# Transformer-conv layers on one Trainium2 core: both one-hots made by ACT, denominators summed as columns behind the values, two PSUM areas in the last chunk

## The chip, the cores and the metric

The kernel runs on one core of one Trainium2 chip. The metric is the device time of one execution in microseconds; for the kernel before it was 3714.55 us as the median of three runs (3714.32 to 3724.34). The engines are PE (TensorE), DVE (VectorE), ACT (ScalarE), POOL (GpSimd) and SP (SyncE).

## The reference

Four graph layers over 3125 nodes of 128 features and 50,000 edges sorted by target node. The change is in the fourth, which applies a transformer convolution twice; a layer norm and a ReLU stand before it and a residual sum behind it.

```python
def _transformer_conv(x, src, dst, Wq, bq, Wk, bk, Wv, bv, Ws, bs):
    q = (x @ Wq + bq).reshape(N, HEADS, CH)
    k = (x @ Wk + bk).reshape(N, HEADS, CH)
    v = (x @ Wv + bv).reshape(N, HEADS, CH)
    alpha = (q[dst] * k[src]).sum(-1) / jnp.sqrt(CH)
    amax = jax.ops.segment_max(alpha, dst, num_segments=N)
    ea = jnp.exp(alpha - amax[dst])
    denom = jax.ops.segment_sum(ea, dst, num_segments=N)
    a = ea / jnp.maximum(denom, 1e-16)[dst]
    out = jax.ops.segment_sum(a[:, :, None] * v[src], dst, num_segments=N)
    return out.reshape(N, HEADS * CH) + x @ Ws + bs
h = relu(_transformer_conv(h, src, dst, Wq0, ...))
h = relu(_transformer_conv(h, src, dst, Wq1, ...))
x = x + h
```

HEADS is 4 and CH is 32.

## The kernel before

A first stage (lines 296 to 395) cuts the sorted edges into NS = 416 slots of P = 128 edges, so that the edges of a slot all go to one tile of 128 nodes. It leaves on chip, for each slot, the tile times 128 (tnI), the edge's row in that tile (dlT, in fp16 dl16, and in memory dl_dram), the source rows (i3), and for each group of G = 8 slots a base tile (baseI) and each slot's offset from it (offI). A chain on DVE (do, an object of class Chain) makes these: each operation waits for the one before.

The two transformer-conv layers are calls of l3_layer. A node stage (not changed) computes keys, values, queries and skip terms of all nodes and stores keys and values as rows of 256 floats in tab3. Then l3_edges walks the slots: NB = 4 chunks of GC = 13 groups of 8 slots, 52 groups. Its loop on each engine runs over c = 0 to 4: in chunk c it scores the groups n of chunk c, and sums the groups m of chunk c - 1, one of each in turn. So chunk 0 has scores alone, and in c = 4 (called the last chunk here) the 13 groups of the fourth chunk are summed with nothing beside them.

- POOL (line 1508) gathers for each slot 128 rows of tab3 with an indirect DMA, into one of NROW = 4 row buffers of a group each. Before it fills one again it waits for the scores (s_al) and for the copy of the values (s_vc).
- SP copies the dl values of a group to all partitions (dlb_b).
- DVE one_hot_t (L1622) compares them with the partition number: oht_b, 128 x 1024 in fp32. PE lookup (L1557) multiplies it with the queries, which gives each edge its query in PSUM (banks 0 to 3, two buffers, LOOK).
- DVE scores (L1628, L1630) multiplies keys and queries and sums over each head: ALc. ACT keep_values (L1532) copies the values into one of NVAL = 14 buffers, so that the row buffer comes free.
- When 13 groups are scored, weights(c) finds the segment maximum with scans on DVE (L1658, L1673) and transposes on PE, ACT takes Exp (L1543, L1544), and DVE copies the weights to WTc (L1692), splits them in two fp16 parts, value and rest (EXc, L1695 to L1697), and corrects the seam between chunks (L1699 to L1704).
- For a group m of the sums, DVE weigh multiplies the values by their weights (L1636) and then makes a second one-hot, ohb_b in fp16 (L1641). ACT one_hot_wide (L1526) widens it to fp32, oh_b. PE sums loads the offsets into registers, waits until DVE has emptied the PSUM area (s_fl), zeroes it with matmuls by zeros (L1567, L1569), multiplies oh_b with the values into banks 4 and 5 (L1574, each slot at its offset) and ohb_b with EXc into bank 6 (L1577). DVE flush adds both to the sums in hid (L1647) and to EXacc (L1649).
- DVE does in each step: weigh(m), flush(m - 1), one_hot_t(n + 1), scores(n). In chunks 1 to 4 it first loads the 13 base registers (L1713).
- combine (L1768 to L1778) adds the two parts of the denominators, divides, and adds the skip term. The results go to memory behind the second layer.

## Time and profile before

| | us |
|---|---|
| median of three runs | 3714.55 (3714.32 to 3724.34) |
| the profiled execution | 3718.12 |
| its span | 3716.3 |
| PE busy | 1764.1 (47%) |
| DVE busy | 2037.3 (55%) |
| ACT busy | 819.6 (22%) |
| POOL busy | 2182.8 (59%) |
| table loads of ACT in the two layers | one (L1543), 1.28 |

The profile is one execution, seen by the hardware profiler; times are in us from the span's start. The two transformer-conv layers reach from 2371 us to the end. Busy shares are means over stages with different limits, so they are read by stage below. In rows, "idle before" tells how long an engine had nothing to do ahead of a group and what ended that; "issue" is time in which it waited for nothing that the profile shows.

### The profile page before, as it was taken

The page shows a single profiled execution, that of the slowest core. Times are in us where ns is not written, and L with a number is a line of the kernel's source. Part 1 is how long each engine was busy: PE and PEld are TensorE (multiplying, and loading weights), DVE is VectorE, ACT ScalarE, POOL GpSimd, SP SyncE. Part 2 cuts the span into 40 slices and gives each one's busy share as a digit, 9 for nine tenths or more (in the row PEclk, how much of TensorE's full clock was granted, in tenths as well). Part 3 has the DMA queues.
Part 4 walks back from the last instruction along what each step waited for, and adds up shares of the span by engine and source line. Part 5 has one row for each costly group of instructions (what it writes and reads, how often), then busy time and mean ns, then how long its engine had stood idle before and what let it go on. Part 6 is the DMA issues. An engine that isn't in the chain of part 4 may idle for free. (4 is left out here: it accounts for less than half of the span.)

```text
span 3716.3 us, 37764 instructions
## 1 busy us (share of the span) xinstructions
PE 1764.1 (47%) x10383; PEld 1470.4 (40%) x10384; DVE 2037.3 (55%) x4588; ACT 819.6 (22%) x1248; POOL 2182.8 (59%) x2250
## 2 busy tenths in 40 slices
PE   2335555222764566564333333535555453455554
PEld 1234444121762344443333333335455433345543
DVE  7563222788766666665111111537767663567767
ACT  1003333111322666662000000111121101112111
POOL 0677777000650677775677775377777307777760
PEclk8555555555887787776656565767787776778777
DMA  2545554000553222221211112344444114444430
GB/s 62 142 126 140 126 127 124 12 0 23 148 152 93 82 53 53 53 53 39 63 53 53 53 53 41 109 129 124 118 129 122 49 52 132 125 120 125 124 101 18
DMA packets 220822, 325.15 MB, mean 87 GB/s; under 512 B 39469, under 2 KB 146214, under 8 KB 220656
## 3 DMA queue, kind: packets, MB, share of 16 engines
q0 software_dynamic: 80192, 192.68, 20.2%
q1 hardware_dynamic: 132975, 116.72, 10.9%
q10 hardware_dynamic: 7488, 13.63, 1.3%
q8 instruction: 92, 1.51, 0.2%
q14 instruction: 75, 0.61, 0.1%
HBM read 271.66 MB, written 52.02 MB: 87 GB/s over the span
## 5 line engine op out<-in xcount | busy, mean ns | idle before, releaser
L1508 POOL DMA_INDIRECT A<-tab,i x832 | 844.1, 1015 | 465.8 <-issue 252.4
L1303 POOL DMA_INDIRECT A<-tab,A x832 | 791.4, 951 | 410.1 <-issue 253.1
L1336 PE MATMUL ps<-A 128*128 128x128 f32 x1664 | 367.8, 410 | 541.0 <-DMA A<-tab,A 536.5
L1336 PEld LDWEIGHTS ps<-A 128*128 128x128 f32 x1664 | 340.3, 312 | 576.5 <-issue 576.5
L653 POOL DMA_INDIRECT A<-tab,A x416 | 421.2, 1013 | 201.4 <-issue 126.5
L1557 PE MATMUL ps<-A 128*128 x1664 | 268.3, 328 | 184.9 <-DVE A L1622 159.1
L1628 DVE TENSOR_TENSOR A<-A,ps 128x1024 f32<-128x1024 f32 x104 | 126.8, 1219 | 377.9 <-DMA A<-tab,i 377.0
L1358 DVE TENSOR_SCALAR A<-iota_row,A 128x128 f32<-128x128 f32 x416 | 87.5, 297 | 435.5 <-PE ps L1336 422.7
L1557 PEld LDWEIGHTS ps<-A 128*128 128x128 f32 x1664 | 248.6, 237 | 195.0 <-issue 194.8
L1574 PE MATMUL ps<-A 128*128 128x128 f32 x1664 | 283.8, 341 | 49.0 <-ACT A L1526 30.2
L1574 PEld LDWEIGHTS ps<-A 128*128 128x128 f32 x1664 | 265.0, 250 | 69.0 <-issue 61.3
L596 ACT ACTIVATE A<-A 125x416 f16<-125x416 f16 x400 | 222.1, 629 | 214.3 <-DVEq L820 189.1
L1532 ACT ACTIVATE A<-A 128x1024 f32<-128x1024 f32 x104 | 109.6, 1054 | 563.5 <-DMA A<-tab,i 563.5
L701 PEld LDWEIGHTS ps<-A 128*128 128x128 f32 x832 | 186.9, 332 | 114.8 <-issue 114.4
L701 PE MATMUL ps<-A 128*128 x832 | 182.1, 382 | 102.7 <-DVE A L735 102.5
L1358 DVE TENSOR_SCALAR A<-iota_row,dlT 128x128 f32<-128x128 f32 x416 | 126.9, 305 | 177.3 <-PE ps L1340 149.2
L1526 ACT ACTIVATE A<-A 128x1024 f32<-128x1024 f16 x104 | 109.9, 1057 | 451.9 <-DVE A L1641 451.9
L880 POOL CAST SM<-A 128x104 f16 x52 | 28.9, 555 | 300.7 <-PEq L905 264.6
L1567 PE MATMUL ps<-zeros 128*128 128x512 bf16 x208 | 78.2, 465 | 255.2 <-DVE SM L1649 255.2
L601 ACT ACTIVATE A<-A,ones 125x416 f16<-125x416 f16 x292 | 160.7, 628 | 150.2 <-PE ps L608 150.0
L742 DVE COPY A<-ps 128x96 f32<-128x96 f32 x52 | 13.4, 258 | 312.0 <-DMA A<-tab,A 312.0
L608 PE MATMUL ps<-hid 125*128 125x416 f16 x216 | 81.4, 549 | 176.6 <-DVE hid L589 176.6
(372 smaller groups left out, 3349.3 us busy)
## 6 DMA issues: line engine op xcount, KB each, us to landing
spill<-A SPq DMA_DIRECT2D x52, 512.0 KB, 3.3
A<-spill SPq DMA_DIRECT2D x52, 512.0 KB, 3.9
A<-dl_dram SPq DMA_DIRECT2D x104, 256.0 KB
A<-tab,A POOLq DMA_INDIRECT x1248, 2.6
A<-dl_dram ACTq DMA_DIRECT2D x52, 256.0 KB, 3.5
A<-tab,i POOLq DMA_INDIRECT x832
A<-tab SPq DMA_DIRECT2D x3, 1600.0 KB, 13.1
tab<-A SPq DMA_DIRECT2D x5, 768.0 KB, 8.0
```

Source lines behind the costliest of these rows:

```text
L596: a.activation(mid[k][0:EP, :], iota_ns[0:EP, :], ACT.Abs, bias=phi[:, e:e + 1], scale=-1.0).then_inc(signal, 1)
L601: a.activation(buf[k][0:EP, LW:LN], mid[k][0:EP, :], ACT.Relu, bias=ones[0:EP, 0:1], scale=-1.0).then_inc(signal, 1)
L653: g.indirect_dma_start(out=rows_b[n % 4][:, k, :], out_offset=None, in_=tab0, in_offset=bass.IndirectOffsetOnAxis(ap=i0[:, s:s + 1], axis= ...
L701: last = pe.matmul(ps[:, n % 2, k * ADS_N:(k + 1) * ADS_N], oht_b[n % 2][:, k * P:(k + 1) * P], NDA[:, ds(tiles[k] >> 2, ADS_N)], start=Tr ...
L1303: g.indirect_dma_start(out=rows_b[n % 4][:, k, :], out_offset=None, in_=table, in_offset=bass.IndirectOffsetOnAxis(ap=idx[:, s:s + 1], axis=0)
L1336: last = pe.matmul(psf[:, ds(tiles[k], P)], oh_b[n % 2][:, k * P:(k + 1) * P], rows_b[n % 4][:, k, :], start=False, stop=False, skip_group ...
L1358: ins = v.tensor_scalar(oh_b[n % 2][:, k * P:(k + 1) * P], iota_row[:, :], loc[:, s:s + 1], None, ALU.is_equal)
L1508: g.indirect_dma_start(out=rows_b[n % NROW][:, k, :], out_offset=None, in_=tab3, in_offset=bass.IndirectOffsetOnAxis(ap=i3[:, s:s + 1], ax ...
L1526: a.activation(oh_b[m % 2], ohb_b[m % 2].rearrange("p k n -> p (k n)"), ACT.Copy).then_inc(s_oh, 1)
L1557: last = pe.matmul(LOOK[n % 2][:, k * P:(k + 1) * P], oht_b[n % 2][:, k * P:(k + 1) * P], QSf[:, ds(tiles[k] * 2, D)], start=True, stop=True)
L1574: pe.matmul(SUMP[:, ds(offs[k], P)], oh_b[m % 2][:, k * P:(k + 1) * P], val_b[m % NVAL][:, k * P:(k + 1) * P], start=False, stop=False, sk ...
L1628: v.tensor_tensor(k_part, k_part, LOOK[n % 2].rearrange("p (k d) -> p k d", k=G), ALU.mult).then_inc(s_prod, 1)
```

## The change

- one_hot_t goes from DVE to ACT, as Abs(p - dl) in place in dlb_b and then Relu(1 - that). ACT does it before the other work of its step.
- The second one-hot is made by ACT as well: eight Abs over 128 columns each (iota16 minus the slot's column of dlT, into gap_b) and one Relu over all 1024 into oh_b. DVE's L1641 and ACT's widening copy go. ACT waits for the weights of the chunk once (s_w), not for a DVE one-hot of each group.
- Values are held in buffers of 132 columns a slot: 128 values and 4 weights, which ACT copies behind them. One matmul of 132 columns for each slot sums both. The fp16 parts of the weights, the eight matmuls of 8 columns and the second part of EXacc go.
- The PSUM area is three banks of three tiles of 132 columns (a window of WIN = 9 tiles in place of 8). Offsets are computed in the first stage to fit, with six more DVE operations on one row.
- In the last chunk groups take two such areas in turn, banks 4 to 6 and 0 to 2, and PE waits for the flush of the group before the last one.
- flush adds 9 tiles of 128 and 9 of 4 columns. weights has three DVE operations less, combine two.

```diff
--- before.py
+++ after.py
@@ -52,6 +52,8 @@
 KL0, KL1 = 3, 6
+VW = D + H
+WIN = 9
...
                 do(v.tensor_scalar(tnI[:, :], ps[0:1, 5, 0:NS], float(P), None, ALU.mult))
-                do(v.tensor_scalar(tb, ps[0:1, 5, 0:NS].rearrange("a (g k) -> a g k", k=G)[:, :, 0], float(NT - G), float(P), ALU.min, ALU.mult))
+                do(v.tensor_scalar(tb, ps[0:1, 5, 0:NS].rearrange("a (g k) -> a g k", k=G)[:, :, 0], float(NT - WIN), float(P), ALU.min, ALU.mult))
                 do(v.tensor_copy(baseI[:, :], tb))
                 do(v.tensor_copy(tf, tnI[:, :]))
                 do(v.tensor_tensor(tf.rearrange("a (g k) -> a g k", k=G), tf.rearrange("a (g k) -> a g k", k=G),
                                    bc(tb.unsqueeze(2), [1, NS // G, G]), ALU.subtract))
+                do(v.tensor_scalar(tf, tf, VW / P, None, ALU.mult))
+                for e in (3, 6):
+                    do(v.tensor_scalar(tg, tf, float(VW * e), 512.0 - 3 * VW, ALU.is_ge, ALU.mult))
+                    do(v.tensor_tensor(tf, tf, tg, ALU.add) if e == 6 else v.tensor_copy(th, tg))
+                do(v.tensor_tensor(tf, tf, th, ALU.add))
                 do(v.tensor_copy(offI[:, :], tf))
...
-        val_b = ([A2[:, 1024 * k:1024 * (k + 1)] for k in range(6)] + [A3[:, 1024 * k:1024 * (k + 1)] for k in range(4)]
-                 + [A2[:, 12800 + 1024 * k:12800 + 1024 * (k + 1)] for k in range(3)] + [A4[:, 0:1024]])
-        oh_b = [A4[:, 1024 * k:1024 * (k + 1)] for k in (1, 2)]
-        ohb_b = [A4[:, 3072 + 512 * k:3584 + 512 * k].bitcast(F16).rearrange("p (k n) -> p k n", k=G) for k in range(2)]
-        dlb_b = [A4[:, 4096 + 512 * k:4608 + 512 * k].bitcast(BF16) for k in range(2)]
-        Xc = A3[0:RB, 4096:4608]
-        Yc, Mc = A4[0:RB, 5120:5632], A4[0:RB, 5632:6144]
-        ALc, WTc = A4[:, 6144:6144 + RB * H], A4[:, 6560:6560 + RB * H]
-        EXc = A4[:, 6976:6976 + RB * H].bitcast(F16).rearrange("p (s w) -> p s w", w=2 * H)
+        GV = G * VW
+        val_b = ([A2[:, GV * k:GV * (k + 1)] for k in range(6)] + [A3[:, GV * k:GV * (k + 1)] for k in range(4)]
+                 + [A2[:, 12800 + GV * k:12800 + GV * (k + 1)] for k in range(3)] + [A4[:, 0:GV]])
+        val_b = [b.rearrange("p (k w) -> p k w", k=G) for b in val_b]
+        oh_b = [A4[:, GV + 1024 * k:GV + 1024 * (k + 1)] for k in range(2)]
+        gap_b = A4[:, 3104:3616].bitcast(F16)
+        dlb_b = [A4[:, 3616 + 512 * k:4128 + 512 * k].bitcast(BF16) for k in range(2)]
+        Yc, Mc = A4[0:RB, 4640:5152], A4[0:RB, 5152:5664]
+        ALc, WTc = A4[:, 5664:5664 + RB * H], A4[:, 6080:6080 + RB * H]
+        Xc = A3[0:RB, 4224:4736]
         CCf = SM[0:H, 0:NS + 1]
         CIf, CIb = SM[0:RB, 424:428], SM[0:RB, 428:432]
         EDG = SM[0:RB, 432:436]
-        EXacc = SM[:, 512:512 + NT * 2 * H]
+        EXacc = SM[:, 512:512 + NT * H]
         FAC, DIF = SM[:, 716:720], SM[0:1, 720:724]
         ROW0 = SM[0:1, 724:852]
         CCb = SM[0:H, 852:852 + RB + 1]
         LOOK = [ps[:, 2 * h:2 * h + 2, :].rearrange("p a n -> p (a n)") for h in range(2)]
-        SUMP = ps[:, 4:6, :].rearrange("p a n -> p (a n)")
-        XPO, SCR = 6, 7
+        SUMB = [ps[:, b:b + 3, :] for b in (4, 0)]
+        SCR = 7
 
...
+
+            def window(m):
+
+                return SUMB[m % 2 if m >= (NB - 1) * GC else 0]
...
                 @block.scalar
                 def _(a):
+                    def one_hot_t(n):
+                        a.wait_ge(s_dl[n % 2], 16 * (n // 2 + 1))
+                        a.activation(dlb_b[n % 2], dlb_b[n % 2], ACT.Abs, bias=iota_p[:, 0:1], scale=-1.0).then_inc(s_ab, 1)
+                        a.wait_ge(s_ab, n + 1)
+                        if n >= 2:
+                            a.wait_ge(s_look, n - 1)
+                        a.activation(oht_b[n % 2], dlb_b[n % 2], ACT.Relu, bias=ones[:, 0:1], scale=-1.0).then_inc(s_oht, 1)
+
                     def one_hot_wide(m):
-                        a.wait_ge(s_ohb, m + 1)
+                        if m % GC == 0:
+                            a.wait_ge(s_w, m // GC + 1)
+                        a.activation(val_b[m % NVAL][:, :, D:VW],
+                                     WTc[:, (m % GC) * G * H:(m % GC + 1) * G * H].rearrange("p (k h) -> p k h", k=G),
+                                     ACT.Copy).then_inc(s_wc, 1)
+                        if m:
+                            a.wait_ge(s_oh, m)
+                        for k in range(G):
+                            ins = a.activation(gap_b[:, k * P:(k + 1) * P], iota16[:, :], ACT.Abs,
+                                               bias=dlT[:, m * G + k:m * G + k + 1], scale=-1.0)
+                        ins.then_inc(s_gap, 1)
+                        a.wait_ge(s_gap, m + 1)
                         if m >= 2:
                             a.wait_ge(s_sum, m - 1)
-                        a.activation(oh_b[m % 2], ohb_b[m % 2].rearrange("p k n -> p (k n)"), ACT.Copy).then_inc(s_oh, 1)
+                        a.activation(oh_b[m % 2], gap_b, ACT.Relu, bias=ones[:, 0:1], scale=-1.0).then_inc(s_oh, 1)
 
                     def keep_values(n):
                         a.wait_ge(s_rows[n % NROW], 16 * G * (n // NROW + 1))
                         if n >= NVAL:
                             a.wait_ge(s_sum, n - NVAL + 1)
-                        a.activation(val_b[n % NVAL].rearrange("p (k d) -> p k d", k=G), rows_b[n % NROW][:, :, D:2 * D],
-                                     ACT.Copy).then_inc(s_vc, 1)
-
+                        a.activation(val_b[n % NVAL][:, :, 0:D], rows_b[n % NROW][:, :, D:2 * D], ACT.Copy).then_inc(s_vc, 1)
+
+                    one_hot_t(0)
                     for c in range(NB + 1):
                         for j in range(GC):
+                            if c < NB and c * GC + j + 1 < NG:
+                                one_hot_t(c * GC + j + 1)
                             if c:
                                 one_hot_wide((c - 1) * GC + j)
...
                     def sums(m):
                         pe.load(tile_regs[G:2 * G], offI[0:1, m * G:(m + 1) * G])
-                        offs = [pe.snap(r, min_val=0, max_val=(G - 1) * P) for r in tile_regs[G:2 * G]]
+                        offs = [pe.snap(r, min_val=0, max_val=1024 + 2 * VW) for r in tile_regs[G:2 * G]]
+                        sw = window(m)
                         if m:
-                            pe.wait_ge(s_fl, m)
-                        for b in range(2):
-                            pe.matmul(ps[:, 4 + b, :], zeros[:, 0:64].bitcast(BF16), zeros[:, 0:256].bitcast(BF16),
+                            pe.wait_ge(s_fl, m - 1 if m > (NB - 1) * GC else m)
+                        for b in range(3):
+                            pe.matmul(sw[:, b, 0:3 * VW], zeros[:, 0:64].bitcast(BF16), zeros[:, 0:3 * VW // 2].bitcast(BF16),
                                       start=True, stop=False, skip_group_check=True)
-                        pe.matmul(ps[:, XPO, 0:2 * H * G], zeros[:, 0:64].bitcast(BF16), zeros[:, 0:H * G].bitcast(BF16),
-                                  start=True, stop=False, skip_group_check=True)
                         pe.wait_ge(s_oh, m + 1)
                         pe.wait_ge(s_wt, m + 1)
+                        pe.wait_ge(s_wc, m + 1)
+                        flat = sw.rearrange("p a n -> p (a n)")
                         for k in range(G):
-                            pe.matmul(SUMP[:, ds(offs[k], P)], oh_b[m % 2][:, k * P:(k + 1) * P],
-                                      val_b[m % NVAL][:, k * P:(k + 1) * P], start=False, stop=False, skip_group_check=True)
-                        for k in range(G):
-                            last = pe.matmul(ps[:, XPO, ds(offs[k] >> 4, 2 * H)], ohb_b[m % 2][:, k, :],
-                                             EXc[:, (m % GC) * G + k, :], start=False, stop=False, skip_group_check=True)
+                            last = pe.matmul(flat[:, ds(offs[k], VW)], oh_b[m % 2][:, k * P:(k + 1) * P],
+                                             val_b[m % NVAL][:, k, :], start=False, stop=False, skip_group_check=True)
                         last.then_inc(s_sum, 1)
...
-                    def one_hot_t(n):
-                        v.wait_ge(s_dl[n % 2], 16 * (n // 2 + 1))
-                        if n >= 2:
-                            v.wait_ge(s_look, n - 1)
-                        v.tensor_scalar(oht_b[n % 2], dlb_b[n % 2], iota_p[:, 0:1], None, ALU.is_equal).then_inc(s_oht, 1)
...
                     def weigh(m):
-                        vq = val_b[m % NVAL].rearrange("p (q c) -> p q c", c=C)
+                        vq = val_b[m % NVAL][:, :, 0:D].rearrange("p k (h c) -> p k h c", c=C)
+                        wq = WTc[:, (m % GC) * G * H:(m % GC + 1) * G * H].rearrange("p (k h) -> p k h", k=G)
                         v.wait_ge(s_vc, m + 1)
-                        v.tensor_tensor(vq, vq, bc(WTc[:, (m % GC) * G * H:(m % GC + 1) * G * H].unsqueeze(2), [P, G * H, C]),
-                                        ALU.mult).then_inc(s_wt, 1)
-                        if m >= 2:
-                            v.wait_ge(s_sum, m - 1)
-                            v.wait_ge(s_oh, m - 1)
-                        v.tensor_tensor(ohb_b[m % 2], bc(iota16[:, :].unsqueeze(1), [P, G, P]),
-                                        bc(dl16[:, m * G:(m + 1) * G].unsqueeze(2), [P, G, P]), ALU.is_equal).then_inc(s_ohb, 1)
+                        v.tensor_tensor(vq, vq, bc(wq.unsqueeze(3), [P, G, H, C]), ALU.mult).then_inc(s_wt, 1)
 
                     def flush(m, base):
                         v.wait_ge(s_sum, m + 1)
-                        acc = hf[:, ds(base, G * P)]
-                        v.tensor_tensor(acc, acc, SUMP, ALU.add)
-                        ex = EXacc[:, ds(base >> 4, G * 2 * H)]
-                        v.tensor_tensor(ex, ex, ps[:, XPO, 0:G * 2 * H], ALU.add).then_inc(s_fl, 1)
+                        sums = window(m)[:, :, 0:3 * VW].rearrange("p a (t w) -> p a t w", t=3)
+                        acc = hf[:, ds(base, WIN * P)].rearrange("p (a t w) -> p a t w", a=3, t=3)
+                        v.tensor_tensor(acc, acc, sums[:, :, :, 0:D], ALU.add)
+                        ex = EXacc[:, ds(base >> 5, WIN * H)].rearrange("p (a t w) -> p a t w", a=3, t=3)
+                        v.tensor_tensor(ex, ex, sums[:, :, :, D:VW], ALU.add).then_inc(s_fl, 1)
                         v.wait_ge(s_fl, m + 1)
...
                         do(ins)
-                        wt = heads_of(WTc)
-                        do(v.tensor_copy(EXc[:, :, 0:H], wt))
-                        do(v.tensor_tensor(heads_of(ALc), wt, EXc[:, :, 0:H], ALU.subtract))
-                        do(v.tensor_scalar(EXc[:, :, H:2 * H], heads_of(ALc), PARTS, None, ALU.mult))
                         if c:
                             do(v.tensor_scalar(FAC, ps[:, SCR, RB * H:RB * H + H], 1.0, None, ALU.add))
                             t0 = v.snap(seam_regs[c], min_val=0, max_val=(NT - 1) * P)
                             acc = hf[:, ds(t0, P)].rearrange("p (h c) -> p h c", c=C)
                             do(v.tensor_tensor(acc, acc, bc(FAC.unsqueeze(2), [P, H, C]), ALU.mult))
-                            ex = EXacc[:, ds(t0 >> 4, 2 * H)].rearrange("p (a h) -> p a h", a=2)
-                            do(v.tensor_tensor(ex, ex, bc(FAC.unsqueeze(1), [P, 2, H]), ALU.mult))
+                            ex = EXacc[:, ds(t0 >> 5, H)]
+                            do(v.tensor_tensor(ex, ex, FAC, ALU.mult))
+                        v.nop().then_inc(s_w, 1)
...
                     do(v.memset(CCb[:, RB:RB + 1], -BIG))
-                    one_hot_t(0)
                     for c in range(NB + 1):
                         if c:
                             v.load(base_regs, baseI[0:1, (c - 1) * GC:c * GC])
-                            bases = [v.snap(r, min_val=0, max_val=(NT - G) * P) for r in base_regs]
+                            bases = [v.snap(r, min_val=0, max_val=(NT - WIN) * P) for r in base_regs]
                         for j in range(GC):
                             m, n = (c - 1) * GC + j, c * GC + j
                             if c:
@@ -1719,8 +1736,6 @@
                                 if j:
                                     flush(m - 1, bases[j - 1])
                             if c < NB:
-                                if n + 1 < NG:
-                                    one_hot_t(n + 1)
                                 scores(n)
...
             def combine(v, do):
 
-                den = DEN.rearrange("p (t h) -> p t h", h=H)
-                parts = EXacc.rearrange("p (t w) -> p t w", w=2 * H)
-                do(v.tensor_scalar(den, parts[:, :, H:2 * H], 1.0 / PARTS, None, ALU.mult))
-                do(v.tensor_tensor(den, den, parts[:, :, 0:H], ALU.add))
-                do(v.tensor_scalar(DEN, DEN, 1e-16, None, ALU.max))
+                do(v.tensor_scalar(DEN, EXacc, 1e-16, None, ALU.max))
                 do(v.reciprocal(DEN, DEN))
```

## Rows read from the trace of the kernel before

**Rows 1.** Groups, second layer: shapes, count, busy us, mean ns, idle before.

```profile
L1508 POOL DMA_INDIRECT A<-tab,i x416 | 422.2, 1015 | 267.1 <-POOLq L475 140.6 <-issue 126.2 <-ACT A L1532 0.3
...
L1641 DVE TENSOR_TENSOR A<-iota,dl 128x1024 f16<-128x1024 f16 x52 | 63.3, 1218 | 0.0
```

**Rows 2.** The gather line, both layers: minimum, median, maximum.

```profile
L1508 POOL DMA_INDIRECT A<-tab,i x832: 942/949/2001, 2371.2 to 3607.9; - x167
```

**Rows 3.** Timeline: start us, duration us, engine, line, idle before.

```profile
3325.84 1.22 DVE L1636 TENSOR_TENSOR A<-A 128x1024 f32<-128x1024 f32 x1
3325.89 1.99 POOL L1508 DMA_INDIRECT A<-tab,i  x1 [0.30 <-issue]
```

**Rows 4.** Timeline: first and last of the 69 gathers begun inside L1636.

```profile
2525.17 1.50 POOL L1508 DMA_INDIRECT A<-tab,i  x1 [0.30 <-issue]
...
3604.11 1.00 POOL L1508 DMA_INDIRECT A<-tab,i  x1 [0.30 <-issue]
```

**Rows 5.** Timeline: first and last of four gathers begun inside L1641.

```profile
2638.35 1.97 POOL L1508 DMA_INDIRECT A<-tab,i  x1 [0.30 <-issue]
...
3564.38 1.96 POOL L1508 DMA_INDIRECT A<-tab,i  x1 [0.30 <-issue]
```

**Rows 6.** Groups: the gathers of chunk 0, second layer.

```profile
L1508 POOL DMA_INDIRECT A<-tab,i x103 | 99.2, 963 | 171.7 <-POOLq L475 140.6 <-issue 31.1
```

**Rows 7.** ACT groups, whole span.

```profile
L596 ACT ACTIVATE A<-A 125x416 f16<-125x416 f16 x400 | 222.1, 629 | 214.3 <-DVEq L820 189.1 <-DMA A<-sort_dram 22.5
...
L1526 ACT ACTIVATE A<-A 128x1024 f32<-128x1024 f16 x104 | 109.9, 1057 | 451.9 <-DVE A L1641 451.9
...
L448 ACT ACTIVATE hid<-x,SM 128x128 f32<-128x128 f32 x100 | 39.7, 480 | 2.9 <-DVEq L444 2.9
...
L1543 ACT ACTIVATE A<-A 104x512 f32<-104x512 f32 x8 | 5.0, 629 | 103.7 <-DVE SM L1683 103.7
```

**Rows 8.** Timeline: three Abs of 416 columns in a row.

```profile
454.20 1.70 ACT L596 ACTIVATE A<-A 125x416 f16<-125x416 f16 x3
```

**Rows 9.** Timeline: DVE begins on the last group's landed rows, second layer.

```profile
3611.09 1.22 DVE L1628 TENSOR_TENSOR A<-A,ps 128x1024 f32<-128x1024 f32 x1 [4.39 <-DMA A<-tab,i]
```

**Rows 10.** Timeline: DVE at the end of the last weights, second layer.

```profile
3628.84 0.38 DVE L1695 CAST A<-A 128x416 f16<-128x416 f32 x1
...
3630.29 0.16 DVE L1699 TENSOR_SCALAR SM<-ps 128x4 f32<-128x4 f32 x1
...
3634.68 1.22 DVE L1636 TENSOR_TENSOR A<-A 128x1024 f32<-128x1024 f32 x1 [3.44 <-issue]
```

**Rows 11.** Timeline: the last chunk, PE and DVE.

```profile
3638.28 3.65 PE L1574 MATMUL ps<-A 128*128 128x128 f32 x16 [9.39 <-DVE A L1636]
...
3643.67 0.61 PE L1567 MATMUL ps<-zeros 128*128 128x512 bf16 x2 [1.56 <-DVE SM L1649]
...
3646.51 1.22 DVE L1647 TENSOR_TENSOR hid<-hid,ps 128x1024 f32 x1 [0.49 <-PE ps L1577]
...
3650.74 1.22 DVE L1647 TENSOR_TENSOR hid<-hid,ps 128x1024 f32 x1 [0.49 <-PE ps L1577]
```

**Rows 12.** Timeline: DVE begins the combination, second layer.

```profile
3694.75 0.26 DVE L1768 TENSOR_SCALAR SM<-SM 128x100 f32<-128x100 f32 x1
...
3696.39 3.49 DVE L1773 TENSOR_TENSOR hid<-hid,SM 128x3200 f32<-128x3200 f32 x1
```

**Rows 13.** Timeline and stretch, first layer: last chunk begins and ends.

```profile
2945.38 1.23 DVE L1636 TENSOR_TENSOR A<-A 128x1024 f32<-128x1024 f32 x1 [3.44 <-issue]
...
3011.97 3.49 DVE L1773 TENSOR_TENSOR hid<-hid,SM 128x3200 f32<-128x3200 f32 x1
```

**Rows 14.** Stretch: us, PE, PEld, DVE, ACT, POOL busy (count), granted clock.

```profile
2943.00:3003.00 60.00, 36.55 (x305) 32.12 (x306) 45.47 (x48) 12.95 (x13) 0.00 (x0) 0.81 0.01 1
```

**Rows 15.** Timeline: DVE in the first stage, around the change.

```profile
53.02 0.37 DVE L368 CAST A<-tnI 1x416 f32<-1x416 int32 x1
53.42 0.58 DVE L369 TENSOR_TENSOR A<-A 1x416 f32<-1x416 f32 x1
```

8 lines of the change are left out of this document (4 added, 4 removed).

## The prediction

> **What bounds the kernel now.** I began with the page's busy shares: no engine is above 60% of the span, so an average decides nothing, and I went by stages. The change touches the two transformer-conv layers (from 2371 us to the end) and six small operations in the first stage. Next I read the waits of POOL over the second layer. It makes 416 gathers, one for each 128 edges, and before them its idle time was "issue", 126.2 us or 0.3 each, beside the wait for the layer's beginning and 0.3 us for ACT [rows 1]: it had a free buffer practically always. A gather takes 1015 ns in the mean and 949 in the median [rows 1, 2], so POOL sets the pace: 1.25 us for one that nothing disturbs, some 10.4 us for a group of eight. The reader should see two different regions. While POOL gathers, work saved on DVE is worth nothing by itself. From the last gather on, the weights of the last chunk and then 13 groups of sums stand alone on the path, and only there does shorter work shorten the layer.
>
> There is one way in which DVE reaches POOL. The timeline has a gather of 1.99 us that began 0.05 us after DVE began the multiplication on L1636 [rows 3]; it ends 0.95 us after the point 1.09 us into that operation. Over both layers 69 gathers began inside L1636, and they overran the median by 36.2 us in all; the first and the last are shown [rows 4]. Four began inside L1641, the one-hot that the change takes away from DVE, and took 1.96 to 1.97 us, so 1.01 us more each [rows 5].
>
> **1. One-hots leave DVE, gathers are held up less.** The four hits on L1641 go: 4 x 1.01 = 4.0 us. L1622, the other one-hot, holds gathers up for shorter times. In chunk 0, where DVE runs neither L1636 nor L1641 in steady work, a gather takes 963 ns [rows 6] against the median of 949, so 14 x 104 = 1.5 us a layer, 3.0 in all. Together 7.0 us. L1636 stays, and it starts at the same distance behind the landing of a group's rows, since landing, product, reduction and L1636 follow each other as before; so I leave its 36.2 us alone. The bounds of this term are 0 (the freed gathers run into L1636 instead) and 7.0 + 36.2 (none is hit any more).
>
> Most L1641 operations cost POOL nothing, although DVE reads two SBUF operands in 52 of them a layer, 1.2 us each [rows 1]. The Trainium skill (SBUF — State Buffer, section "SBUF: two separate sides") describes the pair of ports that DVE and GpSimd share as an exclusive lock, held for the whole instruction. If every L1641 held POOL up for its length, 104 x 1.2 = 125 us would come free; the trace has four hits, since a gather that L1636 has held up is usually still running through L1641.
>
> **2. ACT gets the one-hots: is it fast enough?** The form of the new operation is in the trace. Abs of iota minus a column, in fp16, takes 629 ns for 416 columns [rows 7]; three in a row take 1.70 us, so the pitch is (1.70 - 0.63) / 2 = 0.53 [rows 8]. Without a bias column L1526 takes 1057 ns for 1024 columns and L1543 629 for 512 [rows 7]: 428 / 512 = 0.836 ns a column and 0.20 us fixed. The 416 with a bias leave 0.28 fixed. So 128 columns with a bias take 0.39 us at a pitch of 0.29. A group in the last chunk is then: a copy of 32 columns (pitch 0.14, hidden in the wait for the Relu before it), eight Abs 7 x 0.29 + 0.39 = 2.42, Relu over 1024 with a bias column 1.13, two waits for its own results and one for PE 0.12: a cycle of 3.67 us. The bounds of the Abs pitch: 0.20 (no bias column) and 0.385, from L448 with 480 ns for 128 columns and two pointer operands [rows 7]; I take the value by the same form. While POOL gathers, ACT has besides this Abs and Relu over 1024 (2.3) and the copy of the values (1.06), 7.1 us in 10.4. It trails at a chunk's start, priced here at the last one: the rows land at 3611.1 [rows 9] and the weights end at 3629.8 (below), 18.7 later; the values of the first new group leave their buffer 3.8 + 1.06, some 5 us, after that. POOL wants this buffer back four groups after its last gather, which began at 3607.9 [rows 2]: 3607.9 + 1.25 + 4 x 10.4 = 3650.8, 39.7 after the landing. Some 15 us are spare, and every later group gains 3.3. On ACT the copy of the values is queued behind both one-hots; who waits for it is POOL alone, and it has those 15 us. The transfers of SP wait for the first one-hot as before. I cost all this at nothing.
>
> **3. The weights lose three operations.** L1695 begins at 3628.84 and L1699, the next one kept, at 3630.29 [rows 10]: 1.45 us a layer on the path. In chunks 0 to 2 POOL covers the same saving.
>
> **4. The last chunk.** Before, DVE waited 3.44 us on loading 13 registers before the first L1636 [rows 10], and ACT could not begin until L1641 behind it. After, ACT waits for the weights alone and makes its first one-hot during that load. Before, one PSUM area forced zeroing, matmuls and flush into a row: a group costs 3650.74 - 3646.51 = 4.23 us [rows 11], of which PE has 2.84 (3643.67 to 3646.51) and DVE 1.4. With two areas PE and DVE overlap. PE then needs under 2.84 (eight matmuls of 8 columns go, the eight large grow from 128 to 132 columns), DVE one multiplication 1.13, a flush of 1152 columns 1.35 and a small one 0.2, 2.7; ACT with 3.67 is late last. Worked through for the second layer: the weights end at 3634.68 - 3.44 - 1.45 = 3629.8. The first Relu ends at 3633.6 and the thirteenth at 3633.6 + 12 x 3.67 = 3677.6. The first multiplication ends at 3634.45 and PE's slow first group (3.65 us [rows 11]) is made good within two groups. Matmuls and their signal 2.2, flush 1.5, and the combination's first operations 1.1 (the two that go, L1768 and the next, were 0.6 [rows 12]) give 3682.4, where L1773 began at 3696.39: 14.0 us.
>
> The first layer took longer for the same work: from 2945.38 - 3.44 to 3011.97 are 70.0 us [rows 13] against 65.1, because the granted clock was 0.81 in its last chunk [rows 14]. If it ran as above it would gain 18.9. I allow 1.1 for a cold stretch of PE that ACT does not cover: 17.8.
>
> **5. Added in the first stage:** six operations on one row of 416. L368 began 0.40 us before its successor and took 0.37, L369 took 0.58 [rows 15]. Four of the short kind and two of the long at a pitch of 0.62 make 2.9 us. They are in a serial chain on DVE at the stage's end, so all of it is paid.
>
> **Sum:** -14.0 - 17.8 - 7.0 + 2.9 = -35.9 us. The profiled execution took 3718.12 us for a span of 3716.3, 3.6 above the median of 3714.55; both shift alike, so the forecast is 3714.55 - 35.9 = 3679 us for the median (3682 for an execution like the profiled one).
>
> **The rivals.** (a) A short Abs is dearer, as with two pointers: pitch 0.385, cycle 4.42, 13 x 0.75 x 2 = 20 us less gain: 3698. For it speaks that nothing in the trace shows 128 columns with one pointer. Chance 0.10. (b) The short Abs costs the same as the long one, pitch 0.53: the cycle is 5.58, and 13 x 1.91 x 2 = 50 us come back: 3729, slower. This mechanism in the last chunk, ACT in DVE's and PE's place, decides above a pitch of 0.46 (36 us over 26 groups is 1.38 a group, 0.17 an Abs). Against it: time falls with columns in all groups of this kind [rows 7]. Chance 0.03. (c) TensorE stays at its lower level of 1.2 GHz in the last chunk. At that level the first group's matmuls took 3.65 [rows 11]; with its zeroing and 132 columns PE would need 4.7 a group and set the cycle, 1.0 x 13 x 2 = 26 us less gain less the 1.1 allowed: 3704. It was at that level for part of the first layer's last chunk [rows 14], but at 3.67 a group PE rests less than at 4.23. Chance 0.07. (d) ACT reloads its table for each change between Abs or Relu and Exp. A load takes 1.28 us and the two layers have one now (the table of times above); four Exp stretches a layer would make 16, of which two a layer are on the path in the last weights and the others covered: 4 x 1.28 = 5 us, 3684. The Trainium skill (ScalarE: Activation LUTs, section "Table sets: the hidden batching unit") says that relu, copy and abs are in every set; by it (d) cannot happen, and the trace agrees so far as L596 shows no load of its own. Chance 0.03. (e) L1636 hits a gather's start each time: 78 x 1.05 = 82 us in place of 36, 3725, as before. Nothing moves it. Chance 0.03. (f) POOL does wait for ACT at the chunk starts. Each us at the six starts costs 6; a stall of 6 us there would give 3715, of 8 us 3727 and slower. It takes ACT 20 us later than reckoned. Chance 0.03.
>
> **How the numbers follow.** The forecast keeps 0.71. Its own bounds (Abs pitch down to 0.20, where DVE and PE take over at about 2.8 a group and give 22 us more, and L1636's 36) reach down; I hold neither for likely and take 3660 as the low end. The high end takes in (a) and (d) and most of (c): 3703. A measurement of this kernel can tell about 0.3% from no change, that is 11 us. Faster by more than that is below 3703.4: forecast, (a), (d) and half of (c), 0.88. Within: the rest of (c), (e), half of (f) and a share for what I have not seen, 0.07. Slower: (b), half of (f), 0.05.
>
> **What would show it.** The last chunk's flushes stand 3.7 us apart in both layers and ACT has no idle time there; the Abs groups show a mean of 0.39. POOL's waits stay "issue" in all but a few of 416, and its mean gather falls from 1015 to about 1006 ns. Between the last landing and the last chunk the weights are 1.45 shorter. The prediction is wrong if flushes are more than 4.2 apart, if POOL shows waits for ACT, or if the gathers' mean moves by more than 20 ns either way.

## The result, and the profile after

The kernel after takes 3660.27 us (median; 3658.31 to 3663.14) against 3714.86 (3714.32 to 3724.34) for the kernel before on the same chip: a ratio of 0.9847, 95% interval 0.9832 to 0.9863, 54.6 us faster. The forecast was 35.9 us. The profiled executions, 3718.12 and 3663.14 us, differ by 55.0, and the two traces divide that as follows. "Gathers" is the time from the start of a layer's first gather to that of its last; "last chunk" is from there to the start of the multiplication by the inverse sums (L1773 before, L1784 after).

| stretch | before | after | change | forecast |
|---|---|---|---|---|
| up to the first conv gather | 2371.2 | 2377.5 | +6.3 | +2.9 |
| first layer, gathers | 547.5 | 533.3 | -14.2 | -3.5 |
| first layer, last chunk | 93.3 | 74.8 | -18.5 | -17.8 |
| between the layers | 48.2 | 46.9 | -1.4 | 0 |
| second layer, gathers | 547.7 | 534.4 | -13.3 | -3.5 |
| second layer, last chunk | 88.5 | 74.6 | -13.8 | -14.0 |

The last chunks and the first stage came as worked out. Of the missing 19 us, 20.5 lie in the gathers. The groups of the kernel after, whole span (columns as in [rows 1]):

```profile
L1520 POOL DMA_INDIRECT A<-tab,i x832 | 816.8, 982 | 444.7 <-issue 252.8 <-POOLq L483 191.9
...
L1551 ACT ACTIVATE A<-iota,dlT 128x128 f16<-128x128 f16 x832 | 253.0, 386 | 0.0
L1557 ACT ACTIVATE A<-A,ones 128x1024 f32<-128x1024 f16 x104 | 119.3, 1147 | 3.4
L1545 ACT ACTIVATE A<-A 128x32 f32<-128x32 f32 x104 | 22.2, 214 | 15.2 <-DVEq L1722 15.2
```

The gather line answers to [rows 1, 2]: its median is 946 ns where it was 949, but its mean is 982 for 1015, and 27.3 us of POOL's work are gone (844.1 to 816.8), within 0.2 of the two "gathers" rows of the table (-27.5). The short Abs costs 386 ns, as reckoned (0.39). POOL's waits in the second layer name no engine's work, only the layer's beginning:

```profile
POOL A L1520 <- issue: 126.4, 415, 0.3
POOL A L1520 <- POOLq L483: 120.7, 1, 120.7
```

The timeline of the last chunk, second layer, at its beginning:

```profile
3588.81 0.23 ACT L1545 ACTIVATE A<-A 128x32 f32<-128x32 f32 x1 [3.87 <-DVEq L1722]
3588.94 2.43 ACT L1551 ACTIVATE A<-iota,dlT 128x128 f16<-128x128 f16 x8
3591.40 1.15 ACT L1557 ACTIVATE A<-A,ones 128x1024 f32<-128x1024 f16 x1
3592.24 2.36 DVE L1662 TENSOR_TENSOR A<-A 128x1024 f32<-128x1024 f32 x2 [3.53 <-issue]
...
3593.67 3.88 PE L1608 MATMUL ps<-A 128*128 128x132 f32 x16 [5.77 <-DVE A L1662]
```

and at its end, which answers to [rows 11, 12]:

```profile
3631.49 1.35 DVE L1668 TENSOR_TENSOR hid<-hid,ps 128x1152 f32 x1 [0.94 <-PE ps L1608]
3631.66 1.15 ACT L1557 ACTIVATE A<-A,ones 128x1024 f32<-128x1024 f16 x1
...
3635.16 1.35 DVE L1668 TENSOR_TENSOR hid<-hid,ps 128x1152 f32 x1 [0.95 <-PE ps L1608]
3635.32 1.15 ACT L1557 ACTIVATE A<-A,ones 128x1024 f32<-128x1024 f16 x1
...
3641.43 3.49 DVE L1784 TENSOR_TENSOR hid<-hid,SM 128x3200 f32<-128x3200 f32 x1
```

The flushes stand 3.67 us apart where L1647 stood 4.24 apart, with ACT's Relus at the same distance. ACT makes its first one-hot (3588.94 to 3592.6) while DVE spends 3.53 us on loading registers. The stretch of the last chunk shows ACT busy for 39.11 of 44 us (its last Relu ends at 3636.47, so of the 39.5 us up to there it rests for 0.4) and the clock at 0.98 (columns as in [rows 14]):

```profile
3597.00:3641.00 44.00, 31.50 (x231) 25.95 (x230) 32.84 (x39) 39.11 (x107) 0.00 (x0) 0.98 0.00 1
```

**Where the gathers' time went.** I took what each of the 832 gathers takes above 0.949 us and put it to the DVE operation in which it began. Before, that was 54.6 us, after, 27.2. By operation: 36.2 us (69 gathers) in the multiplication by the weights fell to 21.7 (66); 4.0 in the wide one-hot, and 4.0 in the reduction, L1622 and the flush's operations, fell to 0; the scans hold most of the rest (10.9 and 8.0). Some 2 us more are the 3 ns by which the undisturbed gather is shorter; no run shows why. So the largest share, 14.5 us, came from an operation that the change left alone. What moved is where it stands. One group of the kernel before in steady work, and one of the kernel after. Before:

```profile
3405.61 0.32 SPq L1517 DMA_DIRECT2D A<-dl_dram  x1
```

```profile
3406.02 0.95 POOL L1508 DMA_INDIRECT A<-tab,i  x1 [0.30 <-issue]
...
3409.51 1.22 DVE L1628 TENSOR_TENSOR A<-A,ps 128x1024 f32<-128x1024 f32 x1 [3.93 <-DMA A<-tab,i]
...
3411.90 1.22 DVE L1636 TENSOR_TENSOR A<-A 128x1024 f32<-128x1024 f32 x1
3412.30 1.65 POOL L1508 DMA_INDIRECT A<-tab,i  x1 [0.30 <-issue]
```

After (the first row is SP's issue of dl):

```profile
3366.65 0.32 SPq L1529 DMA_DIRECT2D A<-dl_dram  x1
```

```profile
3370.68 0.95 POOL L1520 DMA_INDIRECT A<-tab,i  x1 [0.30 <-issue]
...
3373.55 1.22 DVE L1653 TENSOR_TENSOR A<-A,ps 128x1024 f32<-128x1024 f32 x1 [5.13 <-DMA A<-tab,i]
...
3375.94 1.22 DVE L1662 TENSOR_TENSOR A<-A 128x1024 f32<-128x1024 f32 x1
...
3376.94 1.04 POOL L1520 DMA_INDIRECT A<-tab,i  x1 [0.30 <-issue]
```

Read three distances. SP issues the 256 KB of dl 3.9 us before the product before, 6.9 us before it after: SP waits for the one-hot that frees the buffer, and ACT makes it earlier than DVE's L1622 did. The product begins 2.54 us behind the end of the group's last gather (3406.97) before, 1.92 after (3371.63); over the groups of chunks 1 to 3 whose product waited for the rows (52 and 61 of 78) the medians are 2.65 and 1.93. And from the start of the multiplication to the start of the next gather it is 0.40 before, 1.00 after (medians 0.65 and 0.99). A gather begun 0.40 into it took 1.65, one begun 1.00 into it 1.04: both end 0.95 us behind the point some 1.09 us into the operation, as in [rows 3]. So the later in the operation a gather begins, the less it is held. This holds for all gathers begun in the first 1.09 us of the multiplication beside gathers, 71 before and 70 after: each takes 0.949 us and 1.09 less its distance, within 0.02 us, but for one in each kernel that began within 0.02 us of the multiplication and was not held.

The traces also show that it is the transfer that moves the landing. Before, the last packet of dl is done behind the end of the group's last gather in 46 of the 52 groups, and their rows land at a median of 2.69 us; in the other 6 it is done by then, and they land at 1.90. After, it is done by then in 55 of 61 groups, which land at 1.92; the 6 others land at 2.74.

### The profile page after: what moved, and what is told of

Same layout as the page of the kernel before. It is cut to its first block and busy times, and to the rows that moved or that the text cites. A ratio compares the mean times of both kernels' runs of the same rounds, so it can differ in the third digit from the quotient of the medians.

```text
span 3661.3 us, 36088 instructions
## 1 busy us (share of the span) xinstructions
PE 1765.9 (48%) x9551; PEld 1462.5 (40%) x9552; DVE 1845.3 (50%) x4358; ACT 1313.9 (36%) x2392; POOL 2151.2 (59%) x2250
## 5 line engine op out<-in xcount | busy, mean ns | idle before, releaser
L1520 POOL DMA_INDIRECT A<-tab,i x832 | 816.8, 982 | 444.7 <-issue 252.8
L1344 PE MATMUL ps<-A 128*128 128x128 f32 x1664 | 365.0, 408 | 545.6 <-DMA A<-tab,A 541.3
L1344 PEld LDWEIGHTS ps<-A 128*128 128x128 f32 x1664 | 337.9, 310 | 581.1 <-issue 581.1
L661 POOL DMA_INDIRECT A<-tab,A x416 | 422.2, 1015 | 206.6 <-issue 126.5
L1608 PE MATMUL ps<-A 128*128 128x132 f32 x1664 | 298.0, 351 | 124.6 <-ACT A L1557 102.4
L1590 PE MATMUL ps<-A 128*128 x1664 | 279.5, 338 | 154.6 <-ACT A L1540 153.9
L1608 PEld LDWEIGHTS ps<-A 128*128 128x128 f32 x1664 | 275.6, 255 | 167.7 <-issue 167.2
L1590 PEld LDWEIGHTS ps<-A 128*128 128x128 f32 x1664 | 267.0, 252 | 166.4 <-issue 164.7
L1551 ACT ACTIVATE A<-iota,dlT 128x128 f16<-128x128 f16 x832 | 253.0, 386 | 0.0
L709 PEld LDWEIGHTS ps<-A 128*128 128x128 f32 x832 | 186.9, 332 | 114.3 <-issue 114.0
L709 PE MATMUL ps<-A 128*128 x832 | 182.0, 382 | 102.2 <-DVE A L743 101.6
```

The lines of the kernel that those rows point to most:

```text
L661: g.indirect_dma_start(out=rows_b[n % 4][:, k, :], out_offset=None, in_=tab0, in_offset=bass.IndirectOffsetOnAxis(ap=i0[:, s:s + 1], axis= ...
L709: last = pe.matmul(ps[:, n % 2, k * ADS_N:(k + 1) * ADS_N], oht_b[n % 2][:, k * P:(k + 1) * P], NDA[:, ds(tiles[k] >> 2, ADS_N)], start=Tr ...
L1344: last = pe.matmul(psf[:, ds(tiles[k], P)], oh_b[n % 2][:, k * P:(k + 1) * P], rows_b[n % 4][:, k, :], start=False, stop=False, skip_group ...
L1520: g.indirect_dma_start(out=rows_b[n % NROW][:, k, :], out_offset=None, in_=tab3, in_offset=bass.IndirectOffsetOnAxis(ap=i3[:, s:s + 1], ax ...
L1551: ins = a.activation(gap_b[:, k * P:(k + 1) * P], iota16[:, :], ACT.Abs, bias=dlT[:, m * G + k:m * G + k + 1], scale=-1.0)
L1590: last = pe.matmul(LOOK[n % 2][:, k * P:(k + 1) * P], oht_b[n % 2][:, k * P:(k + 1) * P], QSf[:, ds(tiles[k] * 2, D)], start=True, stop=True)
```

## The experiments

Each ratio is to the kernel before on the same chip, which took 3715.6 us (the runs on the transfer, the later multiplication, the first one-hot and the single area), 3715.8 (the one-hot moved ahead, the second operation and the last one) and 3720.7 (no multiplication).

**Undo only the earlier transfer of dl.**

```diff
@@ sync loop of the kernel after, ahead of the dl transfer of group n
+                        if n >= 16:
+                            sp.wait_ge(s_gap, n - 15)
```

> The changed kernel, with SP issuing each group's dl transfer (256 KB) later: behind the eight Abs of the wide one-hot, some 4 us before the next group's rows have landed, where the kernel before had it (4.0 us before, against 6.9 in the changed kernel). Theory A (the transfer collides with the last gather of a group, its rows land 2.6 us behind the gather's end in place of 1.9, and the value multiplication starts at another phase of the gathers): landing back to 2.6, gathers' mean from 982 back to about 1005 ns, time 3660 + 832 x 0.023 = 3679 us. Theory B (only the two DVE one-hots themselves held gathers up): 982 and 3660, within 3.

3674.37 us (3672.51 to 3676.45), ratio 0.9891 (0.9875 to 0.9908): 14.1 us slower than the kernel after, and the intervals don't touch. The gathers take 833.3 us, 16.6 more. The row of the issue, and the timeline:

```profile
3366.55 0.32 SPq L1531 DMA_DIRECT2D A<-dl_dram  x1
```

```profile
3368.07 0.95 POOL L1520 DMA_INDIRECT A<-tab,i  x1 [0.30 <-issue]
...
3371.42 1.22 DVE L1655 TENSOR_TENSOR A<-A,ps 128x1024 f32<-128x1024 f32 x1 [5.59 <-DMA A<-tab,i]
...
3373.81 1.22 DVE L1664 TENSOR_TENSOR A<-A 128x1024 f32<-128x1024 f32 x1
3374.33 1.52 POOL L1520 DMA_INDIRECT A<-tab,i  x1 [0.30 <-issue]
```

Issued 4.9 us before the product, the transfer makes the rows land 2.32 us behind the last gather (median) in place of 1.93; here the gather then begins 0.52 into the multiplication and takes 1.52. The time put to the multiplication goes from 21.7 back to 35.9 us (72 gathers), before it was 36.2. DVE's work, ACT's and the last chunks (41.2 us for twelve flushes) are as in the kernel after. One wait on SP thus takes back the 20.5 us that the forecast had not counted, but for some 4.

**Move the multiplication and not the transfer.**

```diff
@@ vector loop of the kernel after, ahead of weigh(m)
+                                if c < NB:
+                                    v.memset(A4[:, 6500:7140], 0.0)
```

> The changed kernel, with a memset of 640 columns on DVE (0.65 us) ahead of each value multiplication while POOL gathers. Theory A: a gather now begins 0.35 us into the multiplication where it began 1.0 us in, and is held 0.7 us in place of 0.08; over some 60 of the 78 multiplications this is 40 us, so gathers' mean about 1030 ns and time 3700 us. Theory B: DVE has some 4 us of idle time in each group, nothing waits: 3660, within 3.

3707.12 us (3704.16 to 3708.99), ratio 0.9979 (0.9969 to 0.9988): 46.8 us slower than after. The landing is as early as in the kernel after (1.94), but the multiplication stands at a median of 0.31 before a gather's start in 64 of the 78 steps (46.5 us of holds), and the gathers take 863.1 us, mean 1037 ns, more than in the kernel before. Part of this comes of the two operations together: 14 gathers, begun inside the memset or up to 0.1 us ahead of it, are held through it and the multiplication behind it.

```profile
3208.67 2.58 POOL L1520 DMA_INDIRECT A<-tab,i  x1 [0.30 <-issue]
3208.77 0.59 DVE L1736 MEMSET A<- 128x640 f32 x1
...
3209.28 1.16 DVE L1662 TENSOR_TENSOR A<-A 128x1024 f32<-128x1024 f32 x1
```

So an early landing alone is worth nothing; it is worth what it does to the distance.

**Early landing with DVE's one-hot still in the way**: the kernel before, the one-hot of the next group ahead of the multiplication.

```diff
@@ vector loop of the kernel before
+                            if c < NB and n + 1 < NG:
+                                one_hot_t(n + 1)
                             if c:
                                 weigh(m)
...
-                                if n + 1 < NG:
-                                    one_hot_t(n + 1)
                                 scores(n)
```

> The kernel before, with the first one-hot made on DVE ahead of the value multiplication in each step, not behind the flush. Nothing moves to ACT. The dl transfer then goes out some 7 us before the next landing, so by theory A the rows land 1.9 us behind the last gather; but the multiplication starts 0.7 us later behind the scores, 1.9 + 2.4 + 0.7 = 5.0 us behind that gather as in the kernel before (2.6 + 2.4). If the phase of the multiplication alone sets how long gathers are held, the mean stays near 1015 ns and the time near 3715. If early landing itself were the gain, 3695.

3728.12 us (3723.87 to 3735.09), ratio 1.0039 (1.0027 to 1.0050): slower than before. The landing came early here too (1.95), yet the multiplication, pushed back by the one-hot, stands 0.51 before a gather; 33.2 us are put to it (62 gathers), some 3 less than before. But 16 gathers begin in the first 0.1 us of the wide one-hot right behind it, where they lose 1.02 each, 16.3 us (4 gathers and 4.0 us before), and another 14.4 us go to the reduction and the one-hot ahead of the multiplication, whose gathers are held through what follows (4.0 before). So it came 13 us above the 3715 of the theory of the distance and 33 above the other: the theory was right on the multiplication and left out its neighbours.

**The first one-hot alone on ACT**, the rest as before.

```diff
@@ kernel before: one_hot_t leaves the vector block; scalar block:
+                    def one_hot_t(n):
+                        a.wait_ge(s_dl[n % 2], 16 * (n // 2 + 1))
+                        a.activation(dlb_b[n % 2], dlb_b[n % 2], ACT.Abs, bias=iota_p[:, 0:1], scale=-1.0).then_inc(s_ab, 1)
...
+                            if c < NB and c * GC + j + 1 < NG:
+                                one_hot_t(c * GC + j + 1)
```

> The kernel before, with the first one-hot alone moved to ACT as in the change. Theory A: the dl transfer goes out early, rows land after 1.9 us, 1.0 us phase: gathers lose 4.0 (L1622) and about 15 (L1636) us: 3715 - 19 to 24 = 3691 to 3696. Theory B: 4 us, 3711. In the last chunk nothing changes: 4.24 us between flushes.

3701.0 us (3696.36 to 3702.19), ratio 0.9959 (0.9945 to 0.9973), 14.6 us below the 3715.6 us of the kernel before on that chip. The gathers take 826.6 us, 17.5 less than before; landing 1.94, distance 0.96. So this part carries some two thirds of the gathers' gain without any other. It was less than expected: the multiplication still holds 28.4 us of gathers where the kernel after has 21.7, and the wide one-hot, which stays on DVE here, 3.1 (3 gathers). The median distance hides the difference in the multiplication: 18 gathers begin less than 0.2 us into it, and by the rule of 1.09 less the distance are held 17.7 us, where the kernel after has 11 and 11.2 us. Why more of them fall there is open.

**A second DVE operation behind the multiplication**, an unused one-hot of the size that the change removed.

```diff
@@ vector loop of the kernel after, behind weigh(m)
+                                if c < NB:
+                                    v.tensor_tensor(A4[:, 6500:7012].bitcast(F16).rearrange("p (k n) -> p k n", k=G),
+                                                    bc(iota16[:, :].unsqueeze(1), [P, G, P]),
+                                                    bc(dl16[:, m * G:(m + 1) * G].unsqueeze(2), [P, G, P]), ALU.is_equal)
```

> The changed kernel, with the one-hot that it took from DVE (two SBUF operands, 1024 columns) put back behind each value multiplication while POOL gathers, its result unused. Theory A: it costs what its own hits cost, 4 to 5 us, and nothing else: 3665. Rival (L1641 was what held gathers up through the phases behind it): 3675 to 3680.

3663.9 us (3662.29 to 3664.53), ratio 0.9859 (0.9842 to 0.9875). The 3.6 us over the kernel after are within what the two intervals allow; the gathers' busy time, 819.7 us, is 2.9 up. By the trace 7 gathers began at the start of this operation and lost 7.2 us, a little over 1.0 each, as the four of [rows 5] did; in return the multiplication's holds fell from 21.7 to 16.6 us. So an operation of 1.22 us with two SBUF operands, 78 times beside gathers, costs some 3 us net in this place. The rival, 3675 to 3680, is out.

**No multiplication beside the gathers.** This kernel leaves the multiplication of the values by the weights out for all groups but those of the last chunk; DVE only signals.

```diff
@@ weigh(m) of the kernel after
-                        v.tensor_tensor(vq, vq, bc(wq.unsqueeze(3), [P, G, H, C]), ALU.mult).then_inc(s_wt, 1)
+                        if m < (NB - 1) * GC:
+                            v.nop().then_inc(s_wt, 1)
+                        else:
+                            v.tensor_tensor(vq, vq, bc(wq.unsqueeze(3), [P, G, H, C]), ALU.mult).then_inc(s_wt, 1)
```

> The changed kernel without the value multiplication in the 39 groups of each layer that run beside gathers (the sums there are of unweighted values; this part of the computation is left out), the last chunk as it was. It measures what the multiplication still costs POOL. Theory A: 66 gathers begin inside it and overrun by 21.7 us in all, so gathers' mean 982 - 26 = 956 ns and time 3660 - 22 = 3638. Rival (its holds are made good elsewhere, or other DVE work holds gathers instead): 3650 or more.

3644.77 us (3642.33 to 3646.36), ratio 0.9795 (0.9779 to 0.9811), 15.5 us under the kernel after, or 19 by the two ratios (0.0052 x 3720.7, the time of the kernel before on this chip); the gathers take 797.1 us, mean 958, 19.7 less. The first expectation had 22 us and 3638, its rival 3650 or more; the time lies between, the gathers by the first. These 19.7 us are what the multiplication's hold is still worth there, and the floor for moving it about.

**One PSUM area in the last chunk.**

```diff
@@ kernel after
-                return SUMB[m % 2 if m >= (NB - 1) * GC else 0]
+                return SUMB[0]
...
-                            pe.wait_ge(s_fl, m - 1 if m > (NB - 1) * GC else m)
+                            pe.wait_ge(s_fl, m)
```

> The changed kernel with one PSUM area in the last chunk too. If PE and DVE in a row come to zeroing 0.5, matmuls 2.1, signal 0.2, flush 1.55: 4.3 us a group against 3.66 set by ACT, so 26 x 0.65 = 17 us more: 3677. Rival (ACT alone sets the last chunk): 3660.

3682.94 us (3680.53 to 3683.11), ratio 0.9914 (0.9898 to 0.9931), 22.7 us slower than after. The gathers stay at 816.9 us. Twelve flushes take 49.7 and 51.5 us in the two layers for 41.2; two of them stand 4.13 apart:

```profile
3617.34 1.35 DVE L1668 TENSOR_TENSOR hid<-hid,ps 128x1152 f32 x1 [1.77 <-PE ps L1608]
...
3618.85 0.68 PE L1601 MATMUL ps<-zeros 128*128 128x396 bf16 x3 [2.01 <-DVE SM L1670]
...
3619.36 1.96 PE L1608 MATMUL ps<-A 128*128 128x132 f32 x16
...
3621.47 1.35 DVE L1668 TENSOR_TENSOR hid<-hid,ps 128x1152 f32 x1 [1.42 <-PE ps L1608]
```

Zeroing waits for the flush, the flush for the sums: the row of the kernel before is back, and the second area is worth 8.5 + 10.3 = 19 us by the flushes, most of the 24.8 us by which twelve flushes became shorter (56.1 and 51.1 before, 41.2 twice after).

**Taking ACT off the last chunk's path.** Since ACT's 3.67 us set the pace there, some of its work can be made ahead: the Abs sets of six of the last thirteen groups and two Relus during the last weights, into free buffers, and DVE's 13 registers loaded ahead of the last scores.

```diff
@@ kernel after, scalar block (gaps: eight Abs of one group; ones_of: its Relu)
+                        if c == NB - 1:
+                            a.wait_ge(s_al, NG - 2)
+                            for m in range(M0 + 1, M0 + 6):
+                                gaps(m)
...
@@ vector block, ahead of the last scores of a chunk
+                            if c < NB and j == GC - 1:
+                                regs = base_regs[GC * (c % 2):GC * (c % 2 + 1)]
+                                v.load(regs, baseI[0:1, c * GC:(c + 1) * GC])
```

> The changed kernel, with six of the last chunk's thirteen sets of Abs made by ACT while it would wait for the last weights, two of its Relu too, and DVE's 13 base registers loaded ahead of the last scores. If ACT (3.66 us a group) and the register load (3.4) set the last chunk: its first flush comes about 4 us sooner, the flushes follow at 2.8 to 3.7, and the layer ends 8 to 12 us sooner: 3660 - 16 to 24 = 3636 to 3644. If PE or DVE set it: 3653, the load alone.

3637.24 us (3634.24 to 3642.70), ratio 0.9791 (0.9774 to 0.9808): 23.0 us under the kernel after and 78 under the kernel before, the fastest that computes everything. From the last gather to the combination it takes 64.4 and 64.1 us for 74.8 and 74.6. The Abs stand in the gap of the last weights, and there is no stall of DVE ahead of the first multiplication. The edit makes both changes at once, and the trace divides their 10.4 us a layer: 7.1 by the flushes' pace, which is ACT's part, and 3.3 up to the first flush, where the register load and ACT's early work are not told apart:

```profile
3559.68 7.10 ACT L1562 ACTIVATE A<-iota,dlT 128x128 f16<-128x128 f16 x24
...
3573.07 2.36 DVE L1699 TENSOR_TENSOR A<-A 128x1024 f32<-128x1024 f32 x2
...
3578.53 1.35 DVE L1705 TENSOR_TENSOR hid<-hid,ps 128x1152 f32 x1 [3.09 <-PE ps L1645]
...
3581.16 1.35 DVE L1705 TENSOR_TENSOR hid<-hid,ps 128x1152 f32 x1
```

The flushes are 2.84 us apart in the mean (34.05 for twelve), and it is DVE and PE that are busy (31.7 and 30.8 of 36 us), ACT 25.0:

```profile
3578.00:3614.00 36.00, 30.82 (x230) 25.40 (x229) 31.70 (x37) 25.02 (x62) 0.00 (x0) 0.99 0.00 1
```

## Why the prediction was right and wrong

**The direction and the last chunk** (part 4, and part 3 ahead of it): right. Forecast 14.0 and 17.8, measured 13.8 and 18.5. The steps hold one by one: the first one-hot made under DVE's register load, a cycle of 3.67 (measured 3.66 to 3.67), ACT late last and never idle, twelve flushes in 41.2 us in both layers. ACT's price from the long Abs, less 288 columns at the slope of the others, was 0.39 and 2.42 for eight; the rows show 0.386 and 2.43. The one-area run shows that the second area, and not the shorter DVE list, makes most of the cycle's gain; the last run, where the flushes' pace falls from 3.43 to 2.84 us in the mean of twelve with ACT's work made ahead, shows that ACT was what set it.

**The first stage** (part 5): 2.9 reckoned, 2.8 measured; L374 begins at 54.75 and the last added operation ends at 57.54.

```profile
54.75 0.36 DVE L374 TENSOR_SCALAR A<-A 1x416 f32<-1x416 f32 x1
...
56.96 0.58 DVE L378 TENSOR_TENSOR A<-A 1x416 f32<-1x416 f32 x1
```

The other 3.5 us ahead of the first conv gather belong to no operation of the change: in the seven runs with these six operations that gather begins between 2372.9 and 2378.2, in the three without them at 2371.2, 2371.4 and 2376.1.

**The rivals.** (a) and (b) fall with 386 ns. (c) falls with a granted clock of 0.96 in the first layer's last chunk (2940 to 2980 us) and 0.98 in the second's, and both layers take the same 41.2 us for twelve flushes; PE's first group took 3.88 and was made good. (d): the table is loaded once, as before. (f): POOL waited for no ACT. (e), L1636 hitting every time, had the right mechanism and the wrong sign: something does move it. One sum of the chances is a little off: "Within" adds the rest of (c), (e) and half of (f) to 0.08, not 0.07, before any share for the unseen; nothing hangs on it. Part 2's trail of ACT behind POOL cost nothing, as said.

**The step that failed** is in part 1: "it starts at the same distance behind the landing of a group's rows, since landing, product, reduction and L1636 follow each other as before; so I leave its 36.2 us alone". The distance behind the landing did stay (2.39 us in both groups shown). But POOL's gathers don't start by the landing, they start by POOL's own pace, and the landing moved against that. It moved by what a sentence of part 2 left out: "The transfers of SP wait for the first one-hot as before. I cost all this at nothing." The wait was the same; the one-hot came 3 us earlier, and with it 256 KB that before ran into the last rows of most groups (46 of the 52). The arithmetic was at hand. A gather starts every 1.25 us, 0.30 behind the end of the one before; the multiplication starts 2.39 behind the product. With the product 1.93 behind the last gather's end, the multiplication begins at 1.93 + 2.39 = 4.32 and the fifth gather at 0.30 + 4 x 1.25 = 5.30: 0.98 later, measured 0.99. At the 2.40 of the group shown from the run with the late transfer it is 0.51, measured 0.52. Taken group by group the reckoning gives the measured distance within 0.03 us in all 46 groups before and all 55 after in which the product waited for the rows and the multiplication followed it; where the landing is so late that the fifth gather has begun, the next one counts, 1.25 later. It doesn't give the median over all 78 (0.65 before), since in the others the product began later than its rows landed, or the weights stood between it and the multiplication. The hold is 1.09 less this distance.

The term forecast as -7.0 measured -27.5. Of that the late transfer takes back 16.6 us in the trace of its run and 14.1 in the time. The 7.0 us that part 1 did count came as worked out: 4.0 at the wide one-hot, and 3.2 at L1622 in chunk 0 (forecast 3.0; with the other chunks 4.0 for the reduction, L1622 and the flush). Some 2 us more are the 3 ns of the undisturbed gather. So the step that failed is the nought put to the multiplication: its 36.2 us fell by 14.5, and the holds in the scans by 2.9 beside it. The prediction had named the sign, a mean of the gathers more than 20 ns off: it fell by 33 where 9 were forecast. The term's far bound was 43.2, so the size was inside bounds that I had written down and held for unlikely; the range ended at 3660, where the result lies by the medians (3660.27), and the ratio (0.9847 x 3714.55 = 3657.7) puts it just below.

## What to carry to other kernels

Where one engine sets the pace by itself and another only disturbs it, ask of each edit not how much work it removes but at which point of the pacing engine's period the disturbing operation will stand afterwards, and work it out from the landing. An operation that frees a buffer for a transfer takes that transfer with it when it moves, and the transfer shifts whatever lands beside it. And where a stage at the end runs at one engine's pace, the work of that engine which needs no late data belongs in the waits ahead of it.

## What I had not expected of the hardware

- A 256 KB transfer on SP's queue, issued 3.9 us before the product, goes with rows of the gathers that land 2.65 us behind the last gather in place of 1.93 (issued 6.9 us before); one SP wait brings 2.32 back.
- What stands right ahead of the multiplication matters. Behind a memset of 0.59 us a gather begun 0.10 us ahead of both was held through the two, 2.58 us where 0.95 is usual. The memset alone is not shown to hold one: beside the 2.73 us memset at a layer's beginning, with no multiplication behind it, gathers begun 0.09 ahead of it and 1.16 into it take their usual time.

```profile
2377.48 0.94 POOL L1520 DMA_INDIRECT A<-tab,i  x1 [71.17 <-POOLq L483]
2377.57 2.73 DVE L1724 MEMSET hid<- 128x3200 f32 x1 [4.44 <-PEq L483]
2378.73 0.95 POOL L1520 DMA_INDIRECT A<-tab,i  x1 [0.30 <-issue]
```

- Begun 0.22 us ahead of a multiplication of 1.22 us, a gather takes its usual 0.94 and runs beside it undisturbed; begun 1.00 into it, it loses 0.09. What the 1.22 us cost is thus between 0 and 1.1, by where they meet. The Trainium skill (SBUF — State Buffer, section "SBUF: two separate sides") describes the shared ports as held for the whole instruction; whichever side starts first has them. For a multiplication that comes first the rows agree but for its last 0.13 us (the hold ends 1.09 us into its 1.22); the gather that comes first here does not delay DVE, whose multiplication takes its usual 1.22 us:

```profile
3365.62 0.94 POOL L1520 DMA_INDIRECT A<-tab,i  x1 [0.30 <-issue]
3365.84 1.22 DVE L1662 TENSOR_TENSOR A<-A 128x1024 f32<-128x1024 f32 x1
...
3366.87 1.01 POOL L1520 DMA_INDIRECT A<-tab,i  x1 [0.30 <-issue]
```
